# Where PE waits for the later loads: from ahead of the third step's products to the modulation rows

## The chip, the cores and the metric

The kernel runs on one core of one Trainium2 chip. The metric is the device time of one execution, in microseconds (us). Five engines take part: PE (TensorE, matmuls and transposes), DVE (VectorE), ACT (ScalarE), POOL (GpSimd) and SP (SyncE, which here issues all transfers). Each runs its own list of instructions in order, and they meet through semaphores.

## The reference, cut to what matters

The input x has 16 samples of 256 tokens with 128 features. Two blocks follow each other, and each adds two parts to x, with a scale, a shift and a gate for every sample that come from a small vector c:

```
mod = silu(c) @ wmod                      # per block: sa, ca, ga, sb, cb, gb, one row per sample
h = layernorm(x) * (1 + ca) + sa
x = x + ga * attention(h)                 # block 0: retention; block 1: two transformer layers
h = layernorm(x) * (1 + cb) + sb
x = x + gb * ffn(h)                       # block 0: attention and 8 soft experts; block 1: 8 routed experts
```

The change lies in the start of block 0's retention part (phase A):

```
q, k, v, g = h @ Wq.T, h @ Wk.T, h @ Wv.T, h @ Wg.T
q, k = rotary(q), rotary(k)
o = retention(q, k, v)                    # scores times a decay, times v
o = rmsnorm(o) * gnorm_w * silu(g)
return o @ Wo.T
```

## The kernel before, in words

All 16 samples stay on the core, in the tile X, and the kernel goes through four phases A, B, C and D, one for each part added to x. Phase A is a software pipeline over samples: in step i each engine works on sample i (statistics of the norm), i - 1 (normalised activations, transposes), i - 2 (projections and rotary), i - 3 (scores and outputs), i - 4 and i - 5 (norm, gate and output projection). The order of an engine's work inside a step is the order of the lines of its own function: `pe_a` for PE, `act_a`, `dve_a`, `pool_a`, `sp_a`. The step numbers start at 0, so the third step is i = 2.

Each of the 24 projection matmuls of a sample comes from `product` (lines 264 to 266): a product of two float32 matrices is made from a high and a low part of each, as three matmuls. Four products give v and the gate g, four give q and k with their halves swapped. They read `wa_hi`, `wa_lo` (the parts of the weights, split by ACT on line 504 and DVE on line 633) and `ha_hi`, `ha_lo` (the parts of the activations, lines 552 and 639).

The loads stand at the start of SP's list and wait for nothing (lines 2124 to 2132), each with a semaphore:

- `in_m`: the vectors c, the first modulation matrix and an identity; `in_x0`: X of samples 0 to 3; `in_a`: the weights of the projections (the first 1024 columns of `pa`);
- `in_x`, the five later loads: the rest of `pa` (output weights, cosines, sines, decay), the second modulation matrix, and X of samples 4 to 15 in three pieces;
- `in_b`: the two loads for phase B, the last of 4 MB (`pw`).

`LATER_LOADS * 16` is the value of `in_x` when all five have landed. PE waits for it on line 412, at the head of step 2. DVE waits for it on line 612, in step 2 ahead of the rotary products (lines 614 and 616, which read the cosines and sines), and on line 620.

In PE's step 2 the order is: the products of sample 0 (lines 437 to 461), the two transposes of sample 1's normalised activations (line 469, in `norm_transpose`, line 336), and the modulation rows (lines 470 to 474): four products of silu(c) with halves of the two modulation matrices, which the profile shows as 8 matmuls. ACT copies each out of its bank (line 557). In step 3 PE waits for these four copies (line 415) and for POOL's rotary sum (line 681), and makes the scores of sample 0 (line 383). DVE finishes the modulation rows at the end of its step 3 (`modulation_rows`, line 561), SP stores them to memory (line 2134), and from then on loads each sample's gate row back, spread over the partitions.

The splitting of phase B's weights by ACT (line 537) needs `in_b`, in step 7.

Of the kernel before, what the change touches and what calls it, by code (L numbers as in the profile page):

```python
# [32 lines left out]
def columns(pack, name):  # L33
    at = 0
    for n, w in pack.items():
        if n == name:
            return slice(at, at + w)
        at += w
# [75 lines left out]
def build(nc, x_d, pm_d, pa_d, pb_d, pw_d, pc0_d, pc1_d, pc_tab_d, pd_d, rev_d, modrow_d, gscratch_d, out_d):  # L114
# [6 lines left out]
    with ctx:  # L121
# [15 lines left out]
        def sem(name):  # L137
            return ctx.enter_context(nc.semaphore(name))
# [81 lines left out]
        LATER_LOADS = B // X_FIRST + 1  # L220
        in_m, in_x, in_a, in_b, in_c, in_d = (sem(f"in_{k}") for k in ("m", "x", "a", "b", "c", "d"))
# [111 lines left out]
        def norm_transpose(pe, L, k, b, p, bank):  # L333
            pe.wait_ge(L["xn"], L.n("xn", b * NT + NT))
            for t in range(NT):
                ins = nc.tensor.transpose(bank[:, t * 128:(t + 1) * 128], xn[k][:, p, t, :], ident)  # L336
            ins.then_inc(L["tp"], 1)
# [36 lines left out]
        def pe_a(pe, behind):  # L374
# [33 lines left out]
                            ins.then_inc(SA["av"], 1)  # L408

            def step(s):  # L410
                if s.i == 2:
                    pe.wait_ge(in_x, LATER_LOADS * 16)
                if s.live(3):
                    if s.i == 3:
                        pe.wait_ge(mrow_ch, 4)
# [49 lines left out]
                if s.live(1):  # L465
# [2 lines left out]
                        pe.wait_ge(modT_ready, 4)  # L468
                    norm_transpose(pe, LA, 0, s.b(1), s.p(1), banks[0])
                if s.i == ROWS_STEP:  # L470
                    for k, (l, h) in enumerate(ROWS):
                        wm = columns(PACK_M, f"wmod{l}").start + h * 3 * D
                        nc.tensor.matmul(banks[4 + k][0:B, 0:3 * D], csil[:, l, :], pm[:, wm:wm + 3 * D],
                                         start=True, stop=True).then_inc(mrow_mm, 1)
# [8 lines left out]
                if s.live(5):  # L483
# [6 lines left out]
                    for t in range(NT):  # L490
                        for c in range(2):
                            ins = nc.tensor.matmul(banks[3][:, t * 128:(t + 1) * 128],
                                                   og[:, p, c * T + t * 128:c * T + (t + 1) * 128],
                                                   woA[:, c, :], start=(c == 0), stop=(c == 1))
                    ins.then_inc(SA["wo"], 1)
            pipeline(pe, LAG_A, step, 0, behind)

        def act_a(act, behind):
# [1856 lines left out]
```

## Time and profile before

| | us |
|---|---|
| median of three runs | 1291.32 |
| the three runs | 1285.8, 1291.32, 1291.88 |
| the profiled execution | 1291.2 |
| its span | 1289.2 |

The profile comes from one execution. Its times count from the start of the span. PE is one row for matmuls and transposes, and PEld one for the loads of its stationary operand. In a timeline, a row gives the start, the duration, the engine, the line, the operation with the tiles it writes and reads, and in brackets how long the engine had been idle and what ended that. A matmul's duration overlaps with the next one's, so the pitch from start to start is what one costs. In a view of windows the columns are the stretch, its length, the busy time of each engine with the number of its instructions, the granted clock of PE, the share of the DMA engines and the rate of the transfers.

### The profile page before, as it was taken

Reading aid. Unit: us, or ns where it says so; the run is one execution under the profiler, and the core shown is the slowest. Engines: PE = TensorE matmul, PEld = TensorE weight load, DVE = VectorE, ACT = ScalarE, POOL = GpSimd, SP = SyncE. Lnnn points to the kernel's source line nnn. Section 1 sums busy time; section 2 is a strip of 40 time slices with the busy share of each in tenths; the row PEclk is TensorE's granted clock in tenths of the full one; section 3 lists DMA queues with packets and bytes.
Section 4 is the critical chain, followed back from the end, with each engine's and each line's share of the span. In section 5 each row is a group of like instructions: output and inputs, shape, how many; then the busy total and the mean of one; then the engine's idle time right before and its main releaser. Section 6 shows DMA issues by size and latency. Waiting matters only on the chain.

```text
span 1289.2 us, 25416 instructions
## 1 busy us (share of the span) xinstructions
PE 1178.9 (91%) x7753; PEld 980.6 (76%) x7753; DVE 999.0 (77%) x2910; ACT 935.5 (73%) x2300; POOL 509.5 (40%) x671
## 2 busy tenths in 40 slices
PE   5999878999999999999589999999869998999997
PEld 4898767888888888888467788888656665878886
DVE  4888767777877778779499999999768887677675
ACT  2456336888888888899378889888748997556665
POOL 1455413233443333335443322232265641345455
PEclk9999988999999999999799999999879999989999
DMA  8000004111211212121100000000000000000000
GB/s 293 13 10 10 7 3 153 39 47 42 44 42 40 49 39 46 43 63 49 25 14 18 10 14 2 5 8 9 8 25 18 18 10 2 1 13 26 13 26 21
DMA packets 42902, 42.45 MB, mean 33 GB/s; under 512 B 4352, under 2 KB 41472, under 8 KB 42384
## 3 DMA queue, kind: packets, MB, share of 16 engines
q1 hardware_dynamic: 42768, 40.82, 11.5%
q8 instruction: 64, 1.05, 0.3%
q14 instruction: 70, 0.57, 0.1%
HBM read 38.48 MB, written 2.33 MB: 32 GB/s over the span
## 4 chain that ended last, share of the span: by engine, by line
PE 62%; issue 12%; DVE 12%; POOL 6%; ACT 5%; DMA 2%; POOLq 0%; SPq 0%; DVEq 0%; ACTq 0%
PE bank L264 13%; PE bank L266 12%; PE bank L265 12%; PE bank L1331 4%; PE bank L1716 4%; PE bank L1264 2%; POOL w_b L675 2%; DVE w_d L1854 2%; PE bank L1287 2%; PE bank L1276 2%; PE bank L336 2%; PE bank L1341 1%; ACT w_a L1736 1%; POOL qk L681 1%; DVE w_d L1432 1%
## 5 line engine op out<-in xcount | busy, mean ns | idle before, releaser
L1072 DVE TENSOR_TENSOR lo_b<-w_ab,hi_b 128x512 fp32r<-128x512 f32 x256 | 210.7, 831 | 87.9 <-ACT hi_b L940 87.8
L939 ACT ACTIVATE w_ab<-bank,pb 128x512 f32<-128x512 f32 x256 | 177.0, 691 | 53.3 <-PE bank L266 41.6
L940 ACT ACTIVATE hi_b<-bank,pb 128x512 fp32r<-128x512 f32 x256 | 175.9, 687 | 0.0
L1112 POOL TENSOR_TENSOR summed_b<-summed_b,w_b 128x512 f32<-128x512 f32 x56 | 92.7, 1656 | 184.2 <-DVE w_b L1065 183.9
L312 POOL TENSOR_TENSOR ve<-mv,epsilons 128x2 f32<-128x2 f32 x112 | 26.6, 237 | 257.4 <-DVE mv L295 257.2
L2071 POOL TENSOR_TENSOR w_a<-w_a 128x512 f32<-128x512 f32 x64 | 83.0, 1297 | 87.7 <-ACT w_a L1810 87.3
L264 PE MATMUL bank<-xp_hi,w_hi 128*128 128x512 f32 x256 | 113.7, 444 | 0.0
L264 PE MATMUL bank<-hi_b,w_hi 128*128 128x512 f32 x256 | 101.2, 395 | 1.8 <-DVE lo_b L1072 1.7
L266 PE MATMUL bank<-xp_hi,w_lo 128*128 128x512 f32 x256 | 100.7, 393 | 0.0
L265 PE MATMUL bank<-xp_lo,w_hi 128*128 128x512 f32 x256 | 100.6, 393 | 0.0
L266 PE MATMUL bank<-hi_b,w_lo 128*128 128x512 f32 x256 | 100.5, 392 | 0.0
L265 PE MATMUL bank<-lo_b,w_hi 128*128 128x512 f32 x256 | 100.0, 391 | 0.0
L1794 ACT ACTIVATE w_a<-bank 128x512 f32<-128x512 f32 x72 | 43.2, 601 | 67.5 <-PE bank L266 66.5
L315 POOL TENSOR_TENSOR rs<-ve,nhalf 128x2 f32<-128x2 f32 x112 | 81.5, 727 | 8.8
L1716 PEld LDWEIGHTS bank<-pd,w_e 128*128 128x128 f32 x576 | 76.1, 193 | 6.5 <-issue 0.4
L1716 PE MATMUL bank<-pd,w_e 128*128 128x128 f32 x576 | 76.8, 277 | 0.2 <-ACT w_a L1810 0.2
L2003 DVE SCALAR_TENSOR_TENSOR w_e<-w_a,bank 128x512 f32<-128x512 f32 x72 | 49.4, 686 | 32.5 <-ACT w_a L1794 32.5
L1810 ACT ACTIVATE w_a<-bank,w_d 128x128 f32<-128x128 f32 x256 | 72.8, 374 | 0.6 <-PE bank L1716 0.3
L264 PE MATMUL bank<-h_hi,w_hi 128*128 128x512 f32 x144 | 64.7, 449 | 8.6 <-DVE w_e L2012 8.6
L1736 ACT ACTIVATE w_a<-bank,w_d 128x256 f32<-128x256 f32 x128 | 61.2, 502 | 12.8 <-DVE w_d L1854 12.7
L1372 ACT ACTIVATE w_a<-bank,w_d 128x256 f32<-128x256 f32 x128 | 59.0, 474 | 15.2 <-DVE w_d L1437 14.2
L336 PE MATMUL bank<-pm,xn 128*128 128x128 f32 x256 | 50.6, 289 | 17.9 <-DVE xn L328 11.6
(284 smaller groups left out, 3530.5 us busy)
## 6 DMA issues: line engine op xcount, KB each, us to landing
G_b<-gates SPq DMA_DIRECT2D x128, 128.0 KB, 4.0
pw<-in_pw SPq DMA_DIRECT2D x1, 4096.0 KB, 14.1
gate<-modrow SPq DMA_DIRECT2D x64, 64.0 KB, 2.9
modb<-modrow SPq DMA_DIRECT2D x32, 128.0 KB, 2.9
X<-in_x SPq DMA_DIRECT2D x4, 512.0 KB, 9.5
out<-X SPq DMA_DIRECT2D x8, 256.0 KB, 2.8
pd<-in_pd SPq DMA_DIRECT2D x1, 1993.0 KB, 10.1
pc<-in_pc SPq DMA_DIRECT2D x2, 773.5 KB, 4.9
```

Of the source, the lines that this page charges most:

```text
L264: nc.tensor.matmul(out, w_hi, x_hi, start=start, stop=False)
L265: nc.tensor.matmul(out, w_hi, x_lo, start=False, stop=False)
L266: return nc.tensor.matmul(out, w_lo, x_hi, start=False, stop=stop)
L315: nc.gpsimd.tensor_tensor(out=rs[k][:, p, :], in0=(msq[k] if rms else ve[k])[:, p, :], in1=nhalf[:, 0:NT], op=ALU.pow).then_inc(L["rs"], 1)
L336: ins = nc.tensor.transpose(bank[:, t * 128:(t + 1) * 128], xn[k][:, p, t, :], ident)
L939: nc.scalar.activation(r_b[:, g % 3, :], h_banks[g % 3][:, :], ACT.Relu, bias=bias)
L940: nc.scalar.activation(hi_b[:, c % 4, :], h_banks[g % 3][:, :], ACT.Relu, bias=bias)\
L1072: nc.vector.tensor_tensor(out=lo_b[:, c % 4, :], in0=r_b[:, (m * CHUNKS + c) % 3, :], in1=hi_b[:, c % 4, :].bitcast(fp32), op=ALU.subtract)\
L1112: nc.gpsimd.tensor_tensor(out=summed_b[m % 2], in0=src, in1=gated_b[:, e % 2, :], op=ALU.add).then_inc(SBP["s"], 1)
L1716: ins = nc.tensor.matmul(banks[4 + q][:, t * 128:(t + 1) * 128], hidd[:, q, t * 128:(t + 1) * 128], w2D[:, e, :], start=True, stop=True)
L1736: nc.scalar.activation(Pd[:, h, t, :], banks[h][:, t * T:(t + 1) * T], ACT.Exp, bias=tiny_d[:, 0, b % 2, q:q + 1], accum_out=tiny_d[:, 1, ...
L2071: nc.gpsimd.tensor_tensor(out=summed[:, m % 2, :, :], in0=summed[:, m % 2, :, :], in1=scaled[:, k % 2, :, :], op=ALU.add).then_inc(SF["acc ...
```

## The change

The wait of PE for the five later loads is taken from the head of step 2 and put into the branch of the modulation rows, ahead of their first matmul. `ROWS_STEP` is 2, so it is the same step. Nothing else differs.

```diff
@@ -408,8 +408,6 @@
             def step(s):
-                if s.i == 2:
-                    pe.wait_ge(in_x, LATER_LOADS * 16)
                 if s.live(3):
                     if s.i == 3:
                         pe.wait_ge(mrow_ch, 4)
@@ -468,6 +466,7 @@
                     norm_transpose(pe, LA, 0, s.b(1), s.p(1), banks[0])
                 if s.i == ROWS_STEP:
+                    pe.wait_ge(in_x, LATER_LOADS * 16)
                     for k, (l, h) in enumerate(ROWS):
                         wm = columns(PACK_M, f"wmod{l}").start + h * 3 * D
```

## Rows read from the trace of the kernel before

**Rows 1.** The page: an engine's busy time, share of the span and instructions.

```profile
PE 1178.9 (91%) x7753; PEld 980.6 (76%) x7753; DVE 999.0 (77%) x2910; ACT 935.5 (73%) x2300; POOL 509.5 (40%) x671
```

**Rows 2.** Waits from 0 to 60 us: us in total, times, longest.

```profile
PE bank L264 <- DMA X<-in_x: 7.7, 1, 7.7
```

**Rows 3.** Timeline of PE, 8 to 26 us.

```profile
8.69 0.66 PE L336 MATMUL bank<-pm,xn 128*128 128x128 f32 x2 [1.79 <-DVE xn L328]
17.05 0.58 PE L264 MATMUL bank<-wa_hi,ha_hi 128*128 128x256 f32 x1 [7.69 <-DMA X<-in_x]
...
18.07 0.41 PE L265 MATMUL bank<-wa_lo,ha_hi 128*128 128x256 f32 x1
18.28 0.41 PE L266 MATMUL bank<-wa_hi,ha_lo 128*128 128x256 f32 x1
...
21.69 0.28 PE L264 MATMUL bank<-ha_hi,wa_hi 128*128 128x256 f32 x1
21.81 0.28 PE L265 MATMUL bank<-ha_lo,wa_hi 128*128 128x256 f32 x1
...
22.04 0.38 PE L336 MATMUL bank<-pm,xn 128*128 128x128 f32 x2
22.36 2.75 PE L473 MATMUL bank<-pm,csil 128*16 128x384 f32 x8
25.68 0.94 PE L383 MATMUL bank<-qk 32*128 32x256 f32 x16 [0.57 <-ACT mrow L557]
```

**Rows 4.** Timelines of DVE, POOL and ACT, 9 to 26 us.

```profile
9.15 1.26 DVE L633 TENSOR_TENSOR wa_lo<-pa,wa_hi 128x512 fp32r<-128x512 f32 x2
10.45 0.43 DVE L639 TENSOR_TENSOR ha_lo<-hT,ha_hi 128x256 fp32r<-128x256 f32 x1
...
20.64 0.69 DVE L605 SCALAR_TENSOR_TENSOR w_a<-w_a,bank 128x512 f32<-128x512 f32 x1 [9.03 <-ACT w_a L528]
22.25 0.69 DVE L614 TENSOR_TENSOR w_a<-bank,pa 128x512 f32<-128x512 f32 x1 [0.92 <-PE bank L266]
...
23.61 1.26 POOL L681 TENSOR_TENSOR qk<-w_a 128x512 f32<-128x512 f32 x1 [12.64 <-DVE w_a L616]
...
25.15 0.48 ACT L557 ACTIVATE mrow<-bank 16x384 f32<-16x384 f32 x1 [0.17 <-PE bank L473]
```

**Rows 5.** Timeline of SP's queue, and the page's DMA issues (KB, us to landing).

```profile
13.21 0.46 SPq L2132 DMA_DIRECT2D pw<-in_pw  x1
35.52 0.34 SPq L2134 DMA_DIRECT2D modrow<-mrow  x1
...
pw<-in_pw SPq DMA_DIRECT2D x1, 4096.0 KB, 14.1
```

**Rows 6.** Windows of the first 40 us; the last three columns are PEclk, DMA share, GB/s.

```profile
9.40:17.05 7.65, 0.00 (x1) 0.01 (x1) 2.04 (x5) 1.01 (x2) 1.49 (x2) 1.00 1.20 356
17.05:21.69 4.64, 4.64 (x21) 4.64 (x22) 0.69 (x1) 1.20 (x2) 0.00 (x0) 1.00 0.94 404
...
25.11:25.68 0.57, 0.00 (x1) 0.00 (x1) 0.05 (x1) 0.48 (x1) 0.49 (x2) 1.00 1.60 690
...
35.25:38.55 3.30, 3.30 (x18) 3.22 (x17) 3.27 (x9) 1.20 (x2) 0.06 (x1) 0.51 0.22 30
```

**Rows 7.** Timeline of PE, 32 to 36 us.

```profile
32.41 0.94 PE L383 MATMUL bank<-qk 32*128 32x256 f32 x16 [0.90 <-POOL qk L681]
33.77 1.05 PE L433 MATMUL bank<-pa,w_a 128*128 128x2 f32 x8 [0.43 <-ACT w_a L512]
...
35.59 0.41 PE L264 MATMUL bank<-ha_hi,wa_hi 128*128 128x256 f32 x1
```

**Rows 8.** Windows of later stretches, columns as in rows 6.

```profile
60.00:80.00 20.00, 19.84 (x205) 18.43 (x206) 17.87 (x49) 10.98 (x20) 10.59 (x12) 1.00 0.05 12
...
160.00:180.00 20.00, 14.42 (x75) 12.84 (x74) 11.68 (x19) 6.38 (x17) 4.95 (x4) 0.70 0.02 4
...
200.00:210.00 10.00, 10.00 (x48) 8.39 (x47) 6.29 (x15) 9.92 (x23) 3.82 (x4) 1.00 0.87 356
```

## The prediction

> **What bounds the kernel now.** I read the page's busy shares first. PE is busy for 91% of the span [rows 1], so the kernel is mostly limited by PE, and a change that removes no PE work can gain only where PE sits idle. The view of waits over the first 60 us then names the largest such place: PE waits once, for 7.7 us, for a load of X, at the first product of the third step [rows 2]. The timeline of PE shows it in place: the two transposes of sample 0 at 8.69 us, nothing until 17.05, then the 24 products of sample 0 on line 264 to 266, the two transposes of sample 1 at 22.04, the modulation rows at 22.36, and the scores of sample 0 at 25.68 [rows 3]. The timelines of the other engines show what those products truly need: the low half of the weights is ready at 9.15 + 1.26 = 10.41 us and the low half of sample 0's activations at 10.45 + 0.43 = 10.88 [rows 4]. From 10.9 to 17.05 us PE waits for data that its next 24 products don't read.
>
> **What is moved.** One wait of PE's queue goes from the head of the third step (i = 2) to just ahead of the modulation rows at the end of that step. No matmul, transfer or other wait is added or removed, and the wait instruction itself counts the same in either place. It now stands behind the 24 products and the two transposes; ahead of it nothing reads the later loads. Still queued behind it are the four modulation rows (8 matmuls on the profile) and all of PE's fourth step, whose scores wait for ScalarE's copies of those rows.
>
> **When PE reaches the new place.** The products now start at about 10.95, just after 10.88. Each at the slow pitch takes 18.28 - 18.07 = 0.21 us [rows 3], so 24 take 5.1 us and end at 16.05. That is the slower bound: the pitch fell to 21.81 - 21.69 = 0.12 us after 4.64 us of products [rows 3, 6], and at that pitch throughout they would take 2.9 us and end at 13.85. I take the slow pitch, as PE again comes from an idle stretch. The transposes of sample 1 also wait for VectorE's gate product, which ended at 20.64 + 0.69 = 21.33, 4.28 us after the first product [rows 4]; moved along, that is 15.25, earlier than 16.05. They took 22.36 - 22.04 = 0.32 us fast, at most 0.57 at the slow pitch. PE stands at the new wait by 16.6 us and waits 0.45 us there, or up to 2 us if the clock rises early.
>
> **When the wait ends.** The loads are queued by SP without waiting for anything, so they land at 17.05 as before, unless PE's traffic slows them. The nearest rows: PE idle, the transfers moved 356 GB/s in the 7.65 us ahead of 17.05; PE busy throughout, 404 GB/s in the 4.64 us behind it [rows 6], and again 356 GB/s at 200 to 210 us [rows 8]. I take nothing for it; 404 against 356 gives no sign of a loss.
>
> **What comes behind the wait.** The rows start at 17.05 in place of 22.36: 22.36 - 17.05 = **5.31 us** sooner. ScalarE's last copy and the scores follow 25.68 - 22.36 = 3.32 us behind the rows' start, so the scores move to 20.37. Two other chains must also be there by then. VectorE has its own wait for the same loads, on line 612, ahead of the rotary products. It is hidden now, since those products come at 22.25 [rows 4], and becomes real: VectorE stands there from about 16.05 to 17.05, with the statistics and the low half of sample 1 queued behind it. From its rotary products to the end of POOL's sum took 23.61 + 1.26 - 22.25 = 2.62 us [rows 4], so POOL ends at 19.7, under 20.37: this chain is late next, with 0.7 us to spare. ScalarE's two copies of sample 1's activations need only the transposes and also come sooner.
>
> **Does the shift survive?** SP's store of the modulation rows follows VectorE's work of the fourth step; it was issued at 35.52 and moves to about 30.2 [rows 5]. The 4 MB load ahead of it on the queue was issued at 13.21 and took 14.1 us to land, so it is done by 27.3 [rows 5]; the store meets no transfer. Its own readers are moved along by the same 5.3 us. That load is also wanted by the splits of step 7, far later than 27.3. In the steady steps PE is busy 19.84 of 20 us [rows 8], paced by its own work, so an earlier start is handed on. No later wait is for something with a time of its own. I carry 5.31 us to the end.
>
> **The clock, the one unknown.** Before the first products PE was idle for 7.65 us and then worked 4.64 us at a pitch of 0.21 us, which is 256 columns at 1.2 GHz [rows 3, 6]; the column of granted clock prints 1.00 there, so the pitch decides. Behind the idle 0.57 us ahead of the scores the clock stayed at 1.00 [rows 6]. Behind two idle stretches of 0.90 and 0.43 us, with thin matmuls between them, it was 0.51 from 35.25 to 38.55, and the pitch of the products there is again that of 1.2 GHz [rows 6, 7]. The new wait of about 0.45 us, with 24 full products ahead of it, is nearest to the row of 0.57, so I take the fast clock for the rows. Otherwise they take 2.75 x 0.21 / 0.12 = 4.9 us, 2.1 more; and 3.3 us of products at the low clock behind them, as at 35.25, cost 3.3 x (1 - 0.12 / 0.21) = 1.4. On the other side, the low stretch at 35.25 may not come back: a gain of 1.4 more.
>
> The Trainium skill speaks against this change at this point: its page TensorE: Matmul & The Clock Gate, section "HAM oscillation — how this bites in real kernels", tells of matmuls in short bursts with waits for transfers between them, each burst starting at the low clock, and advises doing the work in one run behind one wait. The change makes two bursts of one. The trace agrees for the long idle stretch of 7.65 us and not for the one of 0.57. By that rule the gain would be the rival A below; by the row it is 5.31.
>
> **Sum.** The profiled execution took 1291.2 us (span 1289.2 and 2.0 around it), 0.1 under the median of the runs, 1291.32. 1291.2 - 5.3 = **1285.9 us**, 0.41% less. About 0.5% (6.5 us) is what a measurement of this kernel can tell from no change, so the forecast, though a gain, lies just inside "same".
>
> **Rivals.**
> A, the new wait puts the clock down (0.16). For it: the low stretch behind idle pieces at 35.25 [rows 7]; against: 0.57 us did nothing. The rows cost 2.1 more, the products behind them up to 1.4: gain 1.8 to 3.2, so 1288.0 to 1289.4 us.
> B, more is gained (0.18). Either the low stretch at 35.25 is also gone (5.3 + 1.4, 1284.5), or the run falls where one of the three runs shown already was, 1285.8 us, and 5.3 under that is 1280.5. What sets that run apart is not in this trace; three of four executions (with the profiled one) were within 0.7 us of 1291.5.
> C, the change doesn't do what it says (0.06): something else that PE waits for holds the products until the loads are in. Against it: both low halves are ready at 10.88 [rows 4]. 1291.2 us.
> D, slower (0.04): the clock falls at the new wait and stays down. The rows at the low clock take 2.1 of the 5.31, and each us at 1.2 GHz behind them loses 0.43, so the change turns to a loss when PE stays low for 3.2 / 0.43 = 7.4 us past the rows, to about 29 us; 15 us more of it would be a loss of 0.5%. To 35 us it gives about 1294. For it: a mean clock of 0.70 over 160 to 180 us [rows 8]; against: under full products the low stretch ended after 3.3 us [rows 6].
>
> **How the numbers follow.** The forecast has 0.56, with 1284.8 to 1287 as its own spread. The range goes from 1280.5 (B with the fastest run) to 1291.2, past A's end of 1289.4 to C, since like runs differ by 0.7 us and both lie close to any bound between them; it leaves out D, half of C and a little of the ends, about 1 in 10. Faster by over 0.5%, under 1284.8: B and 0.08 of the forecast's own case, 0.26. Slower: half of D, and as much for what I don't see, 0.04. The rest, 0.70, is same.
>
> **What would show it.** Right: the first product at about 11 us; no idle stretch of PE over 2 us after that; the modulation rows behind a DMA, at 17.05; VectorE's rotary products behind the same DMA; the scores of sample 0 near 20.4, behind ScalarE's copy; every later step some 5.3 us sooner, up to the last store. A: the rows' 8 matmuls over 4 us. C: products still at 17.05. Wrong: scores waiting for POOL, loads landing later than 17.05, or a shift of 5 us at 26 us that is smaller at 150.

## The result and the profile after

The changed kernel takes 1283.88 us (median of 20 runs, 1278.86 to 1290.99) against 1287.88 (20 runs, 1281.95 to 1294.12): a ratio of 0.996, 95% interval 0.9945 to 0.9975. That is 3.2 to 7.1 us faster, clear of zero, and with its middle inside 0.5%; the two medians by themselves are 4.0 us apart. The forecast was a gain of 5.3 us, 0.41%, and a time of 1285.9 us, 2 us over the measured one. Two errors of opposite sign make up these 2 us: the base that it started from was 3.3 us too high (1291.2 against 1287.88), as the runs known ahead were on the slow side, and by the medians its gain was 1.3 us too large. The measured time lies in the stated range (1280.5 to 1291.2) and a little under the spread given for the forecast's own case (1284.8 to 1287).

The profiled execution took 1282.29 us, 8.9 less than the one of before. That is not the gain: the runs of either kernel spread over some 12 us. What the change does is in the first 25 us. The timeline of PE after, in answer to [rows 3]:

```profile
8.67 0.66 PE L336 MATMUL bank<-pm,xn 128*128 128x128 f32 x2 [1.74 <-DVE xn L328]
10.90 0.58 PE L264 MATMUL bank<-wa_hi,ha_hi 128*128 128x256 f32 x1 [1.57 <-DVE ha_lo L638]
...
15.54 0.30 PE L264 MATMUL bank<-ha_hi,wa_hi 128*128 128x256 f32 x1
15.69 0.28 PE L265 MATMUL bank<-ha_lo,wa_hi 128*128 128x256 f32 x1
...
15.93 0.38 PE L336 MATMUL bank<-pm,xn 128*128 128x128 f32 x2
17.75 2.75 PE L472 MATMUL bank<-pm,csil 128*16 128x384 f32 x8 [1.44 <-DMA X<-in_x]
21.07 0.94 PE L383 MATMUL bank<-qk 32*128 32x256 f32 x16 [0.57 <-ACT mrow L556]
```

The products start at 10.90, as soon as VectorE has the low half of the activations, and no longer at 17.05 behind X. At 15.54 the pitch halves, 4.64 us after the first product as before. The rows stand behind the DMA now, and the scores follow 3.32 us behind their start, as before, 4.61 us sooner. X landed at 17.75 here, 0.7 later than in [rows 3]; counted from the landing the distance would be 5.3. The views of VectorE and POOL, in answer to [rows 4], and of SP, to [rows 5]:

```profile
17.79 0.69 DVE L613 TENSOR_TENSOR w_a<-bank,pa 128x512 f32<-128x512 f32 x1 [2.60 <-DMA X<-in_x]
...
19.15 1.27 POOL L680 TENSOR_TENSOR qk<-w_a 128x512 f32<-128x512 f32 x1 [8.21 <-DVE w_a L615]
...
30.91 0.34 SPq L2133 DMA_DIRECT2D modrow<-mrow  x1
```

VectorE's own wait for the same loads is now the one that holds its rotary products, and POOL's sum ends at 20.42, 0.65 us ahead of the scores: late next, not late. The store is issued 4.61 us sooner. The windows, in answer to [rows 6] and to the first line of [rows 8], with the same columns:

```profile
10.90:15.54 4.64, 4.64 (x21) 4.64 (x22) 1.29 (x3) 1.20 (x2) 0.05 (x1) 1.00 1.17 307
16.31:17.75 1.44, 0.01 (x2) 0.00 (x1) 0.00 (x0) 1.02 (x2) 0.00 (x0) 1.00 1.33 521
17.75:20.50 2.75, 2.75 (x8) 0.69 (x8) 2.67 (x9) 1.44 (x3) 1.35 (x2) 1.00 0.97 419
...
39.25:42.75 3.50, 3.50 (x19) 3.50 (x19) 2.38 (x8) 1.20 (x2) 1.58 (x1) 0.53 0.03 5
60.00:80.00 20.00, 19.84 (x220) 18.17 (x222) 17.64 (x52) 13.00 (x25) 11.64 (x14) 1.00 0.03 9
```

The rows ran at the high clock behind 1.44 us of waiting. The low stretch of PE's clock is still there, at 39.25 in place of 35.25, and one us of the shift is lost on it. The scores of samples 2, 3 and 15 show where, first before and then after:

```profile
42.12 0.94 PE L383 MATMUL bank<-qk 32*128 32x256 f32 x16 [0.47 <-POOL qk L681]
50.59 0.94 PE L383 MATMUL bank<-qk 32*128 32x256 f32 x16
150.46 0.94 PE L383 MATMUL bank<-qk 32*128 32x256 f32 x16
```

```profile
37.51 0.94 PE L383 MATMUL bank<-qk 32*128 32x256 f32 x16 [0.60 <-POOL qk L680]
46.99 0.94 PE L383 MATMUL bank<-qk 32*128 32x256 f32 x16
146.86 0.94 PE L383 MATMUL bank<-qk 32*128 32x256 f32 x16
```

Up to sample 2 the scores are 4.61 us sooner, from sample 3 on only 3.60. Before, the low stretch lay ahead of scores that wait for POOL in any case, and from sample 2 to sample 3 it took 8.47 us; after, it lies between those two, and they are 9.48 us apart. With no low stretch near, as in the kernel with eight matmuls in step 4 below, the distance is 7.98.

### The profile page after: what moved, and what is told of

Its sections match the earlier page's. It is cut to its first block, busy times and chain, and to the rows that moved or that the text cites. A ratio compares the mean times of both kernels' runs of the same rounds, so it can differ in the third digit from the quotient of the medians.

```text
span 1280.2 us, 25415 instructions
## 1 busy us (share of the span) xinstructions
PE 1173.3 (92%) x7753; PEld 976.2 (76%) x7753; DVE 997.9 (78%) x2910; ACT 935.8 (73%) x2300; POOL 508.8 (40%) x671
## 4 chain that ended last, share of the span: by engine, by line
PE 62%; DVE 12%; issue 12%; POOL 6%; ACT 5%; DMA 2%; POOLq 0%; SPq 0%; DVEq 0%; ACTq 0%
PE bank L264 13%; PE bank L266 12%; PE bank L265 12%; PE bank L1330 4%; PE bank L1715 4%; POOL w_b L674 2%; DVE w_d L1853 2%; PE bank L1263 2%; PE bank L1286 2%; PE bank L336 2%; PE bank L1275 1%; ACT w_a L1735 1%; PE bank L1340 1%; DVE w_d L1431 1%; POOL qk L680 1%
## 5 line engine op out<-in xcount | busy, mean ns | idle before, releaser
L1330 PE MATMUL bank<-pc,w_a 128*128 128x128 f32 x512 | 66.9, 287 | 0.3 <-DVE w_a L1490 0.3
```

What stands on the lines that cost most here:

```text
L1330: ins = nc.tensor.matmul(banks[7][:, t * 128:(t + 1) * 128], gl[:, c, t * 128:(t + 1) * 128], w2, start=(c == 0), stop=(c == 3))
```

## The experiments

Unless said otherwise, an experiment changes the changed kernel. Line numbers move by a few between kernels.

**The wait in the middle of the products.** The wait goes from the rows to the place between the 12 products of v and g and the 12 of q and k:

```diff
+                    if s.i == 2:
+                        pe.wait_ge(in_x, LATER_LOADS * 16)
                     pe.wait_ge(SA["m"], SA.n("m", (b - 1) * H0 + 2))
...
                 if s.i == ROWS_STEP:
-                    pe.wait_ge(in_x, LATER_LOADS * 16)
```

> The wait for the later loads stands behind the 12 products of v and the gate, ahead of the 12 of q and k. Theory (the gain is what PE finishes ahead of the loads): 12 products, 2.6 us at the slow pitch, move ahead of the landing; the scores of sample 0 come about 3.0 us later than in the changed kernel (12 products and the transposes now stand behind the wait), near 24.0 us, and the time is 1.5 to 2.5 us under the kernel before. Rival (any early product is enough, since it wakes the clock): scores within 1 us of the changed kernel's. Rival (the gain is only where the clock's low stretches fall): no order among the three kernels at step 3, and none in the medians.

Measured: 0.9987 (0.9969 to 1.0006), no gain that can be told. PE's timeline:

```profile
10.92 0.58 PE L264 MATMUL bank<-wa_hi,ha_hi 128*128 128x256 f32 x1 [1.57 <-DVE ha_lo L639]
...
13.22 0.41 PE L265 MATMUL bank<-ha_lo,wa_hi 128*128 128x256 f32 x1
13.43 0.41 PE L266 MATMUL bank<-ha_hi,wa_lo 128*128 128x256 f32 x1
17.60 0.58 PE L264 MATMUL bank<-ha_hi,wa_hi 128*128 128x256 f32 x1 [3.75 <-DMA X<-in_x]
20.33 0.63 PE L336 MATMUL bank<-pm,xn 128*128 128x128 f32 x2
20.88 3.96 PE L473 MATMUL bank<-pm,csil 128*16 128x384 f32 x8
25.41 0.94 PE L383 MATMUL bank<-qk 32*128 32x256 f32 x16 [0.57 <-ACT mrow L557]
```

The theory has the rows right (20.88, 1.48 us sooner than in [rows 3]) and the scores wrong: 25.41 and not 24.0. All 24 products run at the slow pitch, ahead of the 3.75 us of waiting and behind it, and so does about half of the rows, 3.96 us for 2.75. So it matters that the wait lies behind all the products, and not only that something is done ahead of it: an early product is not enough, as the first rival had it. The run does not show that the wait put the clock down. The last product ahead of it still came at the slow pitch (13.43 - 13.22 = 0.21), so the clock was not seen up before.

**A much longer wait at the rows.** PE waits there for phase B's weights too:

```diff
                 if s.i == ROWS_STEP:
                     pe.wait_ge(in_x, LATER_LOADS * 16)
+                    pe.wait_ge(in_b, 32)
```

> PE also waits for the 4 MB load of phase B's weights at the rows, which nothing there reads: the wait ends near 28 us and not 17.75. Theory (a shift at the rows reaches the end one for one): rows 10.3 us later, scores near 31.4 to 34 us (34 if the rows run at the low clock behind 11 us of idle time), the time 9 to 14 us over the changed kernel and 5 to 10 over the kernel before. Rival (later slack takes the shift up, and the gain measured came from elsewhere): under 5 us over the changed kernel. It also shows what a long wait at this place does to the pitch of the rows' matmuls: 0.34 us each if the clock stays up, about 0.6 if not.

Measured: 1295.55 us, 1.0048 (1.0025 to 1.0071) against the kernel before, 10.2 us over the changed kernel in the same comparison (1285.38). The timeline of PE, then its window of the rows:

```profile
28.50 5.28 PE L473 MATMUL bank<-pm,csil 128*16 128x384 f32 x8 [11.56 <-DMA pw<-in_pw]
34.34 0.94 PE L383 MATMUL bank<-qk 32*128 32x256 f32 x16 [0.57 <-ACT mrow L557]
```

```profile
28.50:33.78 5.28, 5.27 (x8) 0.98 (x8) 0.00 (x0) 1.44 (x3) 0.00 (x0) 0.50 0.00 0
```

The scores come at 34.34, 13.3 us behind the changed kernel's, and those of sample 15 at 158.64, 11.8 behind; the difference of 1.5 is about what the low stretch costs that this execution doesn't have between the two. Most of a shift at the rows, 10.2 us in the medians, does reach the end. The granted clock fell inside the wait, near 20.25, and was 0.50 for all of the rows, 5.28 us for 2.75.

**The wait without X.** The weights and tables among the later loads get a semaphore of their own, and PE at the modulation rows and VectorE at the rotary products wait for that:

```diff
-        LATER_LOADS = B // X_FIRST + 1
+        LATER_LOADS = B // X_FIRST - 1
+        in_w = sem("in_w")
...
-                    pe.wait_ge(in_x, LATER_LOADS * 16)
+                    pe.wait_ge(in_w, 32)
...
-                        dve.wait_ge(in_x, LATER_LOADS * 16)
+                        dve.wait_ge(in_w, 32)
...
-            sp.dma_start(pa[:, NA:], pa_d[:, NA:]).then_inc(in_x, 16)
-            sp.dma_start(pm[:, first:], pm_d[:, first:]).then_inc(in_x, 16)
+            sp.dma_start(pa[:, NA:], pa_d[:, NA:]).then_inc(in_w, 16)
+            sp.dma_start(pm[:, first:], pm_d[:, first:]).then_inc(in_w, 16)
```

> The loads of X for samples 4 to 15 keep their semaphore; the weights and tables among the later loads get one of their own, and PE at the rows and VectorE at the rotary products wait for that alone. Theory: the transfer that the changed kernel waits for at the rows is X, which neither reads; the weights and tables have landed by 12 us, so the wait of 1.44 us at the rows goes, rows at 16.3, scores of sample 0 at 19.6 us, 1.4 us before the changed kernel, and the time 1 to 1.5 us less. Rival (something else holds the rows, or statistics of sample 4 now wait for X): scores still at 21, or an idle stretch in step 4.

Measured: 1283.86 us, 0.9946 (0.9926 to 0.9966).

```profile
15.53 0.38 PE L337 MATMUL bank<-pm,xn 128*128 128x128 f32 x2
15.84 2.75 PE L473 MATMUL bank<-pm,csil 128*16 128x384 f32 x8
19.16 0.94 PE L384 MATMUL bank<-qk 32*128 32x256 f32 x16 [0.57 <-ACT mrow L557]
```

The wait is gone and the scores come 1.9 us before the changed kernel's. The median is 1.5 us less, as expected, but the intervals of this run and of the changed kernel's below overlap. In this execution the shift was gone by the end of the phase (146.88 against 146.86), behind three low stretches of the clock in place of one.

**The changed kernel again.**

> The changed kernel once more, with a second profile and on the same chip as the other three. Theory: the scores of sample 0 again 3.3 us behind the landing of the last piece of X, about 4.6 to 5.3 us before the kernel before, and 3 to 5 us less in the median; single runs scatter by some 10 us, and the scatter goes with the mean granted clock. Rival (the first profile's 8.9 us is the true gain): 7 us or more again.

Measured: 1285.38 us, 0.9968 (0.9950 to 0.9986). Scores at 20.66. The 8.9 us of the first profile don't come back in the medians, which are 4.6 us apart (1289.97 before).

**PE kept busy in step 4.** Eight matmuls of the identity are added where PE was idle:

```diff
+            def fill(n, bank=banks[7]):
+                for _ in range(n):
+                    nc.tensor.matmul(bank[:, 0:128], ident, ident, start=True, stop=True)
...
             def step(s):
+                if s.i == 4:
+                    fill(4)
...
+                    if s.i == 4:
+                        fill(2)
                     pe.wait_ge(SA["sq"], SA.n("sq", b + 1))
...
+                    if s.i == 4:
+                        fill(2, banks[6])
                     pe.wait_ge(SA["m"], SA.n("m", (b - 1) * H0 + 2))
```

> The changed kernel with 8 extra matmuls of the identity, into banks not in use, in the three places of step 4 where PE stands idle (0.90, 0.43 and 0.50 us): ahead of the scores, ahead of the sums of squares, ahead of the q and k products. Theory (the shift of 4.6 us at the rows is partly given back because the idle pieces of step 4 let PE's clock fall, and the low stretch of 3.4 us now meets a fuller PE): no low stretch between 22 and 60 us, 124.3 us from the scores of sample 0 to those of sample 15 in place of 125.8, the time 1 to 1.5 us under the changed kernel. Rival (the low stretch has another cause): it stays, and the extra matmuls cost 0 to 1 us.

Measured: 1284.72 us, 0.9971 (0.9955 to 0.9986); the gain of 1 to 1.5 us over the changed kernel that was expected can't be told. The timeline of PE and two windows, all ahead of the added matmuls:

```profile
14.94 0.28 PE L264 MATMUL bank<-ha_hi,wa_hi 128*128 128x256 f32 x1
15.06 0.28 PE L265 MATMUL bank<-ha_lo,wa_hi 128*128 128x256 f32 x1
...
15.66 0.38 PE L336 MATMUL bank<-pm,xn 128*128 128x128 f32 x2
18.02 4.45 PE L482 MATMUL bank<-pm,csil 128*16 128x384 f32 x8 [1.98 <-DMA X<-in_x]
23.04 0.94 PE L383 MATMUL bank<-qk 32*128 32x256 f32 x16 [0.57 <-ACT mrow L566]
```

```profile
16.03:18.02 1.99, 0.01 (x1) 0.00 (x0) 0.00 (x0) 1.02 (x2) 0.00 (x0) 1.00 1.26 476
18.02:22.47 4.45, 4.45 (x8) 1.02 (x8) 2.87 (x9) 1.44 (x3) 2.31 (x3) 0.62 1.04 450
```

This is the prediction's rival A, in the changed kernel's own code: the clock was up ahead of the wait (15.06 - 14.94 = 0.12), X landed at 18.02, PE waited 1.98 us, and the rows ran at 0.62 of the clock and took 4.45 us. Behind the rows the low stretch was gone, and it took 124.29 us from the scores of sample 0 to those of sample 15, as expected. That the added matmuls did this is not shown: behind the long wait, without them, the low stretch was gone too, and in both executions the clock had been low at the rows just before.

**Two semaphores with the same eight matmuls.**

> Two semaphores with the extra matmuls of step 4. Theory: scores of sample 0 near 19.2, no low stretch in steps 3 to 6, 124.3 us to the scores of sample 15, which come near 143.5 (146.9 without the extra matmuls); the time 2 to 3 us less than with two semaphores alone, some 0.6 to 0.7% under the kernel before. Rival: 146 or later, low stretches as without.

Measured: 1280.97 us, 0.9947 (0.9931 to 0.9962). Scores at 20.13 (the clock rose late, only behind the transposes) and at 144.43, 124.30 us apart, with no low stretch. The ratio is that of two semaphores alone; the 2 to 3 us less that were expected are not there.

**Extra matmuls ahead of the first products.** On the kernel with two semaphores, around the transposes of sample 0:

```diff
+                    if s.i == 1:
+                        for _ in range(3):
+                            nc.tensor.matmul(banks[7][:, 0:128], ident, ident, start=True, stop=True)
                     norm_transpose(pe, LA, 0, s.b(1), s.p(1), banks[0])
+                    if s.i == 1:
+                        for _ in range(3):
+                            nc.tensor.matmul(banks[7][:, 0:128], ident, ident, start=True, stop=True)
```

> The kernel with two semaphores, and six extra matmuls of the identity in PE's idle time ahead of the first products, three ahead of the transposes of sample 0 and three behind them. Theory (with X out of the wait, the 24 products at the slow pitch are on the path): PE's clock is up at or soon after 11 us, the products take 2.9 to 4 us in place of 4.5, the transposes then wait for the gate product near 13.9, scores of sample 0 at 17.5 to 18.5 in place of 19.2, the time 0.5 to 1.5 us less than with two semaphores alone. Rival (the clock rises no sooner): scores at 19.2 or, if the extra matmuls hold up the transposes, later.

Measured: 1279.88 us, 0.9942 (0.9919 to 0.9965).

```profile
9.38 1.49 PE L474 MATMUL bank<-pm 128*128 128x128 f32 x6
11.16 0.58 PE L265 MATMUL bank<-wa_hi,ha_hi 128*128 128x256 f32 x1 [0.29 <-DVE ha_lo L645]
14.67 0.44 PE L337 MATMUL bank<-pm,xn 128*128 128x128 f32 x2
15.04 2.75 PE L479 MATMUL bank<-pm,csil 128*16 128x384 f32 x8
18.36 0.94 PE L384 MATMUL bank<-qk 32*128 32x256 f32 x16 [0.57 <-ACT mrow L563]
```

The products and transposes are done by 15.04, and the scores come 0.8 us before those of two semaphores alone (18.36 against 19.16): inside what was expected, at its slow end. With all three edits together:

> All three: two semaphores, the extra matmuls ahead of the first products and those of step 4. Theory: scores of sample 0 at 17.5 to 18.5, those of sample 15 near 142 to 143, the best of all, some 0.7% under the kernel before. Rival: no better than with two semaphores alone, 0.995.

Measured: 1280.83 us, 0.9948 (0.9935 to 0.9961), scores at 19.21 and 145.01, with a low stretch from 37.5 to 41.2 in spite of the added matmuls. This is the rival, and not the scores at 17.5 to 18.5 and the 0.7% that were expected. The four kernels with two semaphores lie between 0.9942 and 0.9948 with intervals of 0.003 to 0.005; all beat the kernel before, and none can be told from another.

**Four single executions**, two of each kernel:

> The kernel before, one more profiled execution. Theory: the first product starts with the landing of X (17.0 to 18.1 in the executions so far), the clock rises some 4.6 us later, the scores of sample 0 follow 8.6 us behind the landing, 25.6 to 26.7; a low stretch of 3.4 us somewhere in steps 3 to 6; 124.3 to 126.2 us from the scores of sample 0 to those of sample 15.

> As the other look at the kernel before: scores of sample 0 8.6 us behind the landing of X.

> The changed kernel, one more profiled execution. Theory: scores of sample 0 at 3.3 us behind the landing where PE's wait at the rows is under 1.5 us, and near 5.0 us behind it, at the slow pitch, where the wait is near 2 us or more (seen at 1.98). Rival (the length of the wait has nothing to do with it): a short wait with rows of 4 us or more, or a long one with 2.75.

> As the other look at the changed kernel: 3.3 us behind the landing of X after a wait under 1.5 us, near 5.0 after one near 2 us.

PE's rows in the first of the kernel before:

```profile
17.81 0.58 PE L264 MATMUL bank<-wa_hi,ha_hi 128*128 128x256 f32 x1 [8.43 <-DMA X<-in_x]
23.10 0.63 PE L336 MATMUL bank<-pm,xn 128*128 128x128 f32 x2
23.66 2.87 PE L473 MATMUL bank<-pm,csil 128*16 128x384 f32 x8
27.10 0.94 PE L383 MATMUL bank<-qk 32*128 32x256 f32 x16 [0.57 <-ACT mrow L557]
```

X landed 0.76 us later than in [rows 3] and the clock rose only with the rows, so the scores came 9.3 us behind the landing, more than the 8.6 expected. In the second it was 25.33 - 17.07 = 8.3, and the 127.66 us to the scores of sample 15 are over the 126.2 expected. In both of the changed kernel the wait was under 1.5 us (1.09 and 1.41) and the scores 3.3 us behind the rows' start, as expected; neither had a long wait, so the other half of that expectation rests on the kernel with eight added matmuls.

All executions with a profile together; they come from several chips. "Low" is the time of PE at half clock between the two scores, from the granted clock in windows of 0.25 and 0.5 us; times are starts in PE's timeline.

| kernel | wait at the rows | rows took | scores, sample 0 | scores, sample 15 | between | low |
|---|---|---|---|---|---|---|
| before | | 2.75 | 25.68 | 150.46 | 124.78 | 3.4 |
| before, single | | 2.87, 2.75 | 27.10, 25.33 | 152.88, 152.99 | 125.78, 127.66 | 3.4, 10.2 |
| changed | 1.44 | 2.75 | 21.07 | 146.86 | 125.79 | 3.4 |
| changed, again | 0.92 | 2.75 | 20.66 | 146.82 | 126.16 | 6.8 |
| changed, single | 1.09, 1.41 | 2.75, 2.75 | 20.68, 20.74 | 146.91, 146.55 | 126.23, 125.81 | 6.8, 3.4 |
| 8 matmuls in step 4 | 1.98 | 4.45 | 23.04 | 147.33 | 124.29 | 0 |
| wait in the middle | | 3.96 | 25.41 | 151.18 | 125.77 | 3.4 |
| long wait | 11.56 | 5.28 | 34.34 | 158.64 | 124.30 | 0 |
| two semaphores | none | 2.75 | 19.16 | 146.88 | 127.72 | 10.2 |
| with 8 in step 4 | none | 2.75 | 20.13 | 144.43 | 124.30 | 0 |
| with 6 ahead | none | 2.75 | 18.36 | 144.14 | 125.78 | 3.4 |
| with both | none | 2.75 | 19.21 | 145.01 | 125.80 | 3.4 |

## Why the prediction was right, and where it was not

**The idle time and its cause: right.** The products start at 10.90 and need nothing of the later loads (forecast 10.95).

**The gain at the rows: right in size.** Over three executions before and four after, the scores of sample 0 come on the mean at 26.04 and 20.79: 5.25 us apart for the forecast 5.31. Those of sample 15 come at 152.11 and 146.79: 5.3. The measured ratio says 3.2 to 7.1. Some of this closeness is luck: the kernel with eight added matmuls has the same code up to the rows, and with its 23.04 as a fifth execution the gain at sample 0 would be 4.8; and the time at half clock that each side happened to have, which moves sample 15 by up to 3.4 us in the table, was about the same (5.7 and 5.1 us on the mean).

**The length of the new wait: mis-sized.** The step took 0.45 us, because it ended the products at the slow pitch (16.05) and took 17.05 for the landing. It is 0.92 to 1.44 in the changed kernel's four executions and 1.98 in the one with the same code up to there. Two terms are off: the clock rose ahead of the last products, so PE was at the wait by 16.0 to 16.4, and X landed between 17.34 and 18.02. Landing later than 17.05 was one of the prediction's own signs of being wrong. That PE's work slowed the loads is not shown: from 10.90 to 15.54 the transfers moved 307 GB/s beside the products and, in the profile of before, 299 GB/s beside an idle PE, and X landed at 17.57 on the mean of these five executions against 17.31 on the mean of the three of the kernel before, which range from 17.05 to 17.81.

**Rival A: it happens, sometimes.** The prediction weighed the new wait against the idle 0.57 us ahead of the scores and took the high clock. In the changed kernel's four executions, with waits of 0.92 to 1.44 us, it was so. After 1.98 us, in the same code up to there, it was not: the rows took 4.45 us, 1.7 more than 2.75 (the rival's price was up to 2.1), and of the gain at the scores 26.04 - 23.04 = 3.0 us was left, inside the rival's 1.8 to 3.2. So the choice was right four times in five, behind waits that were two to over four times as long as the 0.45 us it was made for; that is in part luck. After 11.56 us the rows took 5.28 us. The Trainium skill (TensorE: Matmul & The Clock Gate, section "HAM oscillation — how this bites in real kernels") tells of bursts parted by waits of 3 to 5 us for transfers, each burst starting slow. The fall in the wait of 11.56 us, a longer one, agrees with it. The waits of 0.57 to 1.44 us are shorter than those it tells of, so the prediction read the page too widely when it set the rule against this change; behind 1.98 us, also shorter, the rows were slow all the same. Nor is the long idle stretch ahead of the first products shown to be what made them slow, as the prediction has it: after, they started behind 1.57 us of idle time in place of 7.69, and the slow pitch lasted 4.64 us as before.

**"The shift survives": right for queues and loads, too simple for the clock.** No later wait took it up: of the 13.3 us of the long wait at the rows 11.8 were left at sample 15, and the rest is about what one low stretch costs. A shift of 5 us at 26 us that is smaller at 150 was another of the prediction's signs of being wrong, and in the first pair of executions it came, 4.61 us and 3.60. But the prediction carried the shift on as if the steps behind it kept their length, and let the low stretch at 35.25 only vanish or stay as it was. It moved, and its cost depends on where it falls. In the table, 124.3 us from scores to scores with no low stretch become 125.8 with one of 3.4 us in the places it takes in the changed kernel, 126.2 with 6.8 and 127.7 with 10.2; in the first profile of before it stood where PE had to wait in any case and cost 0.5. So the first pair of executions gives 3.6 us where the rows gained 4.6.

**Rivals B to D.** The low stretch was not gone in any of the four executions of the changed kernel, so the first half of B is not what happened; its second half was only the scatter: the 20 runs before spread over 12 us. In the 20 runs after, the time goes with the mean granted clock: the six at 0.965 or under have a mean of 1287.7 us, the five at 0.971 or more 1280.9. C is excluded by the start at 10.90. D did not occur: where the clock was low at the rows, that ended with them or within 0.5 us behind them.

**What stays open.** What brings the low stretch in steps 3 to 6 is not settled. With idle pieces of step 4 filled it was absent twice and present once; without, it was present in most executions, but not behind the long wait; and in one single execution of the kernel before, and in the kernel with six matmuls ahead, it came only at 128 to 140 us. From which length of the wait at the rows the clock falls is open too: one execution at 1.98 us is all that there is between 1.44 and 11.56. Two semaphores seem better than the change alone by the timeline (scores 1.9 us sooner), but the medians don't separate them.

## What to carry to other kernels

When an engine waits on a semaphore that several loads share, look at what the instructions queued behind the wait read, one by one, and put the wait at the first that needs it. The Trainium skill (Perfetto Trace Analysis, section "Optimization Strategy") gives the same order of reading: the gap on the busy engine, the semaphore behind it, then the dataflow in the source; here it led one step on, from 7.7 us of waiting to 1.4, and with a semaphore of its own for the weights to none. A gain of a few us at the start of a pipeline is best read as the shift of one landmark there and of a later one, in several executions, since the total of a single one scatters by more than the gain.

## What the runs showed of the hardware that was not expected

PE's pitch halved 4.64 us after the first product both in the profile of before and in that of after, but this is no constant: it came 3.4 us after it with two semaphores (14.40 against 11.03), and in one single execution of the kernel before only with the rows, 5.9 us after it. The column of granted clock printed 1.00 in all these slow starts; later falls it does show (0.50 for the rows behind 11.56 us of waiting). So at the start of this kernel the pitch has to be read and not the column. The landing of the last piece of X, with nothing ahead of it but other loads, differed between executions from 17.05 to 18.02 us.
